# Two of four row pairs' products halved on GpSimd before VectorE's reduction, with other slots in the step

## The chip, the cores and the metric

One Trainium2 chip, all 8 cores. Every core gets the whole batch and makes 8 of the 64 output channels, so the cores run the same program on rolled channels and exchange nothing. The metric is the device time of the slowest core in microseconds (us).

## The reference

The input is 32 images of 64 channels, 56 by 56, in float32. What is computed is

```
x = x + dynamic_conv(groupnorm(x))      # 3x3, its weights made per image: sigmoid(kern . cog_weight) * weight
x = x + relu(batchnorm(deform_conv(groupnorm(x))))
```

The deformable convolution takes 27 maps from a 3x3 convolution (9 row offsets, 9 column offsets, 9 masks), samples the image bilinearly at nine shifted points for each pixel, weighs each by sigmoid(mask), and sums over channels and taps. The batch norm needs the mean over all images, so the last step comes after the last image.

## The kernel before

The 32 images are worked through as 16 pairs (two images side by side on the partitions), each pair in 7 bands of 8 rows. `steps()` (L237) lists 133 steps (q, b): q from -3 to 15, b from 0 to 6. A step does the sampling of band b of pair q and, for later ones, what these need: the column tents and row tents of the next band (g1), the offset convolution of the band after it (g2), the dynamic convolution of pair q+2, the second norm's chunks of pair q+1 (`NORM2`, at b = 2, 4, 5, 6) and the first norm's of q+2 and q+3 (`NORM1`, at b = 3, 6, 0, 1), and small chains for the dynamic weights.

Within a step each engine walks its own list in order, and most of its entries hang on a slot h from 0 to 7 (constants at L92 to L110, such as `OFFSETS_AT`). Slots are no common clock: engines meet through semaphores alone. The rows of a band are four row pairs rp = 0 to 3. For row pair rp:

- TensorE, slots 2rp and 2rp+1: `sample` (L567) makes nine taps' values in four PSUM banks `Vs`, two to a row pair. A row pair's banks come free when VectorE has weighed the row pair two before it.
- VectorE, the same slots: `weigh` (L1033) multiplies each of two image rows' values, 8 channels by 54 terms (9 taps by 6 source rows), with the row weights `wy` into `prod`, which holds two row pairs; `total` (L1048) sums the 54 terms of each of 16 outputs into `yp`.

Other entries that the change touches. VectorE: `row_offsets` opens the step (it waits for ScalarE's `masks`, which waits for TensorE's `turn_offsets`, slot `TURN_AT`); `residual` (`RESIDUAL_AT`) adds the convolution to x; `row_tents` (`ROW_TENT_AT`) writes `wy` after ScalarE's `row_distance`; `offsets` (`OFFSETS_AT`) reads the offset convolution into `om` and `omx`; `gate` and `dyn_split` (steps 5 and 6) make the dynamic weights `sig` and `dw`. GpSimd has one list in this order: `mask_rows` (L1273) multiplies `wy` with the mask, for the next band; `b_low` (L1253) makes the low halves of the second norm's chunk, for two images, each after ScalarE's high half `b_high` (slots `B_HIGH_AT`); `offset_low` (L1265) makes the low halves of the offsets after ScalarE's `offset_high`; `a_low` (L1241) those of the first norm. TensorE's `spread` (L555, slots `SPREAD_AT`) of the next step starts with a wait for `offset_low`, ahead of that step's second sampling half. SP's queue moves windows of `asp` and `bsp`, 4 DMAs each to a step, and the `om` tile.

Of the kernel before, what the change touches and what calls it, by code (L numbers as in the profile page):

```python
# [11 lines left out]
ALU = mybir.AluOpType  # L12
AX = mybir.AxisListType
# [9 lines left out]
BANDS = H // BAND  # L23
BPX = BAND * W
RPS = BAND // 2
PX2 = 2 * W
BLK = W // 2
BC = 32
# [4 lines left out]
TAPS = 9  # L33
SPAN = 6
# [18 lines left out]
ONE_ROW, PX_ROW = CH, CH + 1  # L53
TAP_PAIRS = ((0, 1), (2, 3), (4, 5), (6, 7), (8,))
# [37 lines left out]
SPREAD_AT = {1: 0, 2: 1, 3: 2, 4: 3, 7: 4}  # L92
DIST_AT = {1: 0, 2: 1, 3: 2, 4: 3, 7: 4}
ROW_DIST_AT, ROW_TENT_AT, OFFSETS_AT, OFFSET_HIGH_AT, TURN_AT = 2, 1, 4, 7, 6
Z_OUT_AT = (1, 4)
RESIDUAL_AT = (0, 0, 1, 0, 0, 0, 0)
NORM1_AT, A_HIGH_AT = 3, (4, 7)
NORM2_AT, B_HIGH_AT = 0, (3, 6)
SIGMOID_AT = (3, 4)
GATE_AT, SPLIT_AT = 0, 3  # L100
SMALL_AT = (2, 4)
KERNELS_AT = 2
SCALE_AT = 4
OFF_TAPS = ((), (), (0, 3), (1, 4, 6, 2), (5, 7, 8), (), (), ())
EARLY_CONV_TAPS = ((0,), (3,), (1,), (4, 6), (2,), (5,), (7,), (8,))
CONV_TAPS = ((), (), (), (), (), (0, 3, 1), (4,), (6, 2, 5, 7, 8))
Z_AT = (1, 3)
STATS1 = ((0, 5), (0, 6), (0, 7), (1, 1), (1, 3), (1, 5), (1, 6))
NORM1 = {3: (3, 0), 6: (3, 1), 0: (2, 2), 1: (2, 3)}
NORM2 = {2: (1, 0), 4: (1, 1), 5: (1, 2), 6: (1, 3)}  # L110
# [7 lines left out]
def last_band(c):  # L118

    return min(BANDS - 1, CROWS * (c + 1) // BAND)  # L120

# [6 lines left out]
def build(nc, x, fc1t, fc2t, fc2b, cogt, w0t, wofft, boff, w1t, bias1, gamma, beta,  # L128
          ident_d, grp_d, sel_d, sel_all_d, ramp_d, rows_d, mix_d, tap_rows_d, image_rows_d, out):
    with ExitStack() as ctx:  # L130
# [6 lines left out]
        def sem(name):  # L137
# [54 lines left out]
        xn2 = sb("xn2", [128, CPX])  # L192
        bsp = sb("bsp", [128, 2, PADH, BW], F16)
# [31 lines left out]
                 "d_pe dist_a xw_a v_pe prod_v y_v yt_pe ysb_a sty_v bn_v bn_pe bn_a f_a f_v "  # L225
# [20 lines left out]
        def is_pair(q):  # L246
            return 0 <= q < PAIRS
# [45 lines left out]
        def two_blocks(rows):  # L293

            return bass.AP(rows.tensor, rows.offset,
                           [rows.ap[0], [W, CROWS], [XOFF[1] - XOFF[0], 2], [1, BC]])
# [587 lines left out]
        def _(dve):  # L884
# [163 lines left out]
            def total(q, b, rp):  # L1048
                n = RPS * (BANDS * q + b) + rp
                dve.wait_ge(s["prod_v"], 2 * n + 2)  # L1050
                if q >= 2 and b == 0 and rp == 0:
                    dve.wait_ge(s["yt_pe"], q - 1)
                v.tensor_reduce(yp[:, q % 2, RPS * b + rp, :, :],  # L1053
                                prod[:, n % 2, :, :, :], AX.X, ALU.add)\
                    .then_inc(s["y_v"], 1)
# [28 lines left out]
            for q, b, g1, g2 in steps():  # L1084
# [5 lines left out]
                for h in range(2 * RPS):  # L1090
# [17 lines left out]
                    if is_pair(q) and h % 2:  # L1108
                        total(q, b, h // 2)
# [128 lines left out]
        def _(pool):  # L1238
# [14 lines left out]
            def b_low(q, c):  # L1253
                i = CHUNKS * q + c
                at = slice(1 + c * CROWS, 1 + (c + 1) * CROWS)
                for img in range(2):
                    lo = 64 * img
                    pool.wait_ge(s["b_hi"], 2 * i + img + 1)
                    gp.tensor_tensor(bsp[64 - lo:128 - lo, img, at, 1:1 + 2 * BC].rearrange("p r (b w) -> p r b w", b=2),  # L1259
                                     two_blocks(xn2[lo:lo + 64, :]),  # L1260
                                     bsp[lo:lo + 64, img, at, 1:1 + 2 * BC].rearrange("p r (b w) -> p r b w", b=2),
                                     ALU.subtract).then_inc(s["b_lo"], 1)
                    pool.wait_ge(s["b_lo"], 2 * i + img + 1)
# [16 lines left out]

            gp.memset(woff2[:, :, :, :], 0.0)
# [5 lines left out]
            for q, b, g1, g2 in steps():  # L1287
                if g1 is not None:
                    mask_rows(g1)
                if b in NORM2 and is_pair(q + NORM2[b][0]):  # L1290
                    b_low(q + NORM2[b][0], NORM2[b][1])
                if g2 is not None:
                    offset_low(g2)
                if b in NORM1 and is_pair(q + NORM1[b][0]):
                    a_low(q + NORM1[b][0], NORM1[b][1])
# [49 lines left out]
```

## Time and profile before

| | us |
|---|---|
| median of 3 runs | 1786.46 (1766.69 to 1790.67) |
| the profiled execution, its own time | 1780.6 |
| its span on the slowest core (core 0) | 1778.8 |
| PE busy | 1587.4 (89%) |
| DVE (VectorE) busy | 1501.1 (84%) |
| ACT (ScalarE) busy | 1306.1 (73%) |
| POOL (GpSimd) busy | 699.3 (39%) |

VectorE weighs the first sampled values at 130.6 us and sums the last at 1753.4 us; between them lie 112 sampling steps, behind them the batch norm and the output. Two engines are near full, so the shares alone do not tell which one a step waits for. Matmul ends are modelled: a busy PE can hide waits of some tenths of a microsecond.

### The profile page before, as it was taken

What the parts mean: (1) busy time and instruction counts of PE and PEld (TensorE: products, weight loads), DVE (VectorE), ACT (ScalarE), POOL (GpSimd) and SP (SyncE); (2) the same over time, 40 slices, a digit from 0 to 9 for tenths busy, and PEclk for the clock granted to TensorE, in tenths of its full rate; (3) what the DMA queues carried; (4) which work ended last, traced back from release to release, by engine and by line L of the source; (5) the groups of instructions that cost most, each with busy time, mean ns of one, the idle gap of its engine ahead of it and who ended that gap; (6) DMA issues with size and microseconds to landing.
All of it is one profiled execution on the core that took longest, in us unless ns stands there. A gap on an engine that the chain in (4) does not pass through costs nothing. (4 is left out here: it accounts for less than half of the span.)

```text
span 1778.8 us, 111771 instructions; the slowest of 8 cores (1738.8 to 1778.8 us)
## 1 busy us (share of the span) xinstructions
PE 1587.4 (89%) x50342; PEld 1127.5 (63%) x50342; DVE 1501.1 (84%) x2743; ACT 1306.1 (73%) x2280; POOL 699.3 (39%) x601
## 2 busy tenths in 40 slices
PE   4879999899899999989898999999999999988873
PEld 2447676666666666666666666666666667666653
DVE  5549898889898898988888988899989888888875
ACT  4377687788777887777777777788788778667653
POOL 6263344335433443433443344344434444323310
PEclk9777889999999999999999999999999999999985
DMA  5142232322323232322323223232322322221122
GB/s 161 36 112 83 60 96 65 100 55 81 93 66 94 67 102 61 92 76 69 89 65 99 54 76 95 60 100 63 107 56 78 96 65 73 69 50 57 48 75 91
DMA packets 113401, 139.41 MB, mean 78 GB/s; under 512 B 27345, under 2 KB 101521, under 8 KB 110869
## 3 DMA queue, kind: packets, MB, share of 16 engines
q1 hardware_dynamic: 112917, 132.19, 26.8%
q8 instruction: 398, 6.52, 1.6%
q14 instruction: 86, 0.70, 0.1%
HBM read 30.27 MB, written 44.96 MB: 42 GB/s over the span
## 5 line engine op out<-in xcount | busy, mean ns | idle before, releaser
L586 PE MATMUL Vs<-z,xw 32*56 32x48 f32 x32256 | 648.4, 218 | 68.6 <-issue 55.8
L586 PEld LDWEIGHTS Vs<-z,xw 32*56 32x56 f32 x32256 | 528.5, 131 | 269.7 <-issue 222.2
L1044 DVE TENSOR_TENSOR prod<-Vs,wy 120x432 f32<-120x432 f32 x896 | 508.1, 598 | 83.2 <-PE Vs L586 81.7
L1053 DVE TENSOR_REDUCE yp<-prod 120x16 f32<-120x864 f32 x448 | 471.0, 1051 | 11.6
L794 ACT ACTIVATE dist<-Db 128x448 f32<-128x448 f32 (+1 forms) x560 | 279.5, 499 | 189.4 <-PE Db L563 186.1
L494 PE MATMUL Cv<-asp,dw 128*64 128x448 f16 x2520 | 356.8, 375 | 16.0 <-DVE xa L974 4.2
L802 ACT ACTIVATE xw<-dist 128x448 f32<-128x448 f32 (+1 forms) x560 | 302.3, 540 | 17.8
L1259 POOL TENSOR_TENSOR bsp<-xn,bsp 64x896 f16<-64x896 f32 x128 | 233.0, 1820 | 203.6 <-ACT bsp L740 203.4
L1277 POOL TENSOR_TENSOR wy<-wy,mask 120x432 f32<-120x432 f32 x112 | 106.3, 949 | 408.1 <-issue 257.3
L1248 POOL TENSOR_TENSOR asp<-xn,asp 64x784 f16<-64x784 f32 x128 | 207.5, 1621 | 133.9 <-ACT asp L734 127.8
L525 PE MATMUL Ob<-bsp,woff 128*32 128x224 f16 x5376 | 231.1, 270 | 29.4 <-issue 27.8
L1269 POOL TENSOR_TENSOR oh<-omx,oh 64x224 f16<-64x224 f32 x224 | 135.8, 606 | 287.0 <-ACT oh L763 273.4
L563 PE MATMUL Db<-oh,sel 128*64 128x224 f16 x2016 | 206.8, 275 | 10.3 <-POOL oh L1269 8.3
L494 PEld LDWEIGHTS Cv<-asp,dw 128*64 128x64 f16 x2520 | 143.8, 112 | 109.2 <-issue 29.1
L525 PEld LDWEIGHTS Ob<-bsp,woff 128*32 128x32 f16 x5376 | 133.0, 96 | 56.5 <-issue 36.5
L740 ACT ACTIVATE bsp<-xa,bi,sc 64x896 f16<-64x896 f32 x128 | 144.3, 1128 | 1.7
L763 ACT ACTIVATE oh<-omx 64x224 f16<-64x224 f32 x224 | 86.7, 387 | 64.9 <-DVE omx L1012 60.7
L734 ACT ACTIVATE asp<-xa,bi,sc 64x784 f16<-64x784 f32 x128 | 132.1, 1032 | 1.7
L494 PE MATMUL Cv<-awin,dw 128*64 128x448 f16 x630 | 123.1, 375 | 0.0
L563 PEld LDWEIGHTS Db<-oh,sel 128*64 128x64 f16 x2016 | 79.8, 111 | 64.6 <-issue 36.6
L525 PE MATMUL Ob<-bwin,woff 128*32 128x224 f16 x1344 | 95.4, 268 | 1.3 <-issue 1.3
L540 PE MATMUL Zp<-w,bsp 128*64 128x72 f16 x3584 | 86.8, 203 | 5.6 <-issue 5.6
(134 smaller groups left out, 1611.9 us busy)
## 6 DMA issues: line engine op xcount, KB each, us to landing
bwin<-bsp SPq DMA_DIRECT2D x448, 66.0 KB, 2.3
awin<-asp SPq DMA_DIRECT2D x448, 58.0 KB, 2.1
xa<-in_x SPq DMA_DIRECT2D x16, 1568.0 KB, 8.0
x<-xn SPq DMA_DIRECT2D x64, 392.0 KB, 3.5
offsets<-om SPq DMA_DIRECT2D x112, 112.0 KB
x_own<-xa SPq DMA_DIRECT2D x128, 24.5 KB
xa<-x_own SPq DMA_DIRECT2D x4, 784.0 KB, 9.6
out<-last_mem SPq DMA_DIRECT2D x8, 392.0 KB, 4.0
```

The source lines that it names most:

```text
L494: last = mm(bank[64 * i:64 * i + 64, 0:BPX], dw[:, q % 2, i, part, k * C:(k + 1) * C], pixels, start=(k + part == 0), stop=(k == TAPS - 1 ...
L525: last = mm(Ob[at:at + 32, 0:GPX], woff2[:, i, k, :] if paired else woff[:, k, part, :], pixels, start=(k + part == 0), stop=(k == TAPS - ...
L563: last = mm(Db[64 * i:64 * i + 64, GPX * n:GPX * n + GPX], sel[:, k, :], oh[:, g % 2, i, :], start=True, stop=True)
L586: last = mm(dst.rearrange("p (o k r) -> p o k r", o=OWN, k=TAPS)[:, :, k, :], xw[at:at + BC, g % 2, k, PXB * rp:PXB * rp + PXB], z[at:at + ...
L740: f(bsp[lo:lo + 64, img, 1 + c * CROWS:1 + (c + 1) * CROWS, 1:1 + 2 * BC].rearrange("p r (b w) -> p r b w", b=2), two_blocks(xa[lo:lo + 64 ...
L794: f(dist[:, d % 3, :, :].rearrange("p a n -> p (a n)")[:, 0:n], Db[:, 0:n], ACT.Abs).then_inc(s["dist_a"], 1)
L802: f(xw[:, g % 2, first:first + n, :], dist[:, d % 3, 0:n, :], ACT.Relu, scale=-1.0, bias=1.0)\
L1044: v.tensor_tensor(prod[:, n % 2, i, :, :], Vs[u % 4][0:PXP, 0:m * OWN].rearrange("p (o m) -> p o m", o=OWN), wy[:, g % 2, 2 * rp + i, :, : ...
L1053: v.tensor_reduce(yp[:, q % 2, RPS * b + rp, :, :], prod[:, n % 2, :, :, :], AX.X, ALU.add)\
L1248: gp.tensor_tensor(asp[64 - lo:128 - lo, img, at, 1:1 + W], norm1_out(q, c)[lo:lo + 64, :].rearrange("p (r w) -> p r w", w=W), asp[lo:lo + ...
L1259: gp.tensor_tensor(bsp[64 - lo:128 - lo, img, at, 1:1 + 2 * BC].rearrange("p r (b w) -> p r b w", b=2), two_blocks(xn2[lo:lo + 64, :]), bs ...
L1269: gp.tensor_tensor(oh[64 - lo:128 - lo, g % 2, i, :], omx[lo:lo + 64, :], oh[lo:lo + 64, g % 2, i, :], ALU.subtract).then_inc(s["oh_lo"], 1)
```

## The change

Row pairs 0 and 2 (`HALVED`) get a new step on GpSimd: once both rows are weighed, `halve` adds the second 27 terms of each output onto the first 27, in place, and VectorE's `total` then sums 27 terms instead of 54. `total` of row pair 0 waits for it and moves behind the weighing of row pair 1; that of row pair 2 behind row pair 3. On GpSimd the two halvings stand behind `mask_rows` and between the two images of `b_low`. A good twenty slots of other entries move too.

```diff
+HALVED = (0, 2)
-SPREAD_AT = {1: 0, 2: 1, 3: 2, 4: 3, 7: 4}
-DIST_AT = {1: 0, 2: 1, 3: 2, 4: 3, 7: 4}
-ROW_DIST_AT, ROW_TENT_AT, OFFSETS_AT, OFFSET_HIGH_AT, TURN_AT = 2, 1, 4, 7, 6
-Z_OUT_AT = (1, 4)
-RESIDUAL_AT = (0, 0, 1, 0, 0, 0, 0)
-NORM1_AT, A_HIGH_AT = 3, (4, 7)
-NORM2_AT, B_HIGH_AT = 0, (3, 6)
+SPREAD_AT = {1: 0, 2: 1, 3: 2, 4: 3, 6: 4}
+DIST_AT = {1: 0, 2: 1, 3: 2, 4: 3, 6: 4}
+ROW_DIST_AT, ROW_TENT_AT, OFFSETS_AT, OFFSET_HIGH_AT, TURN_AT = 1, 0, 5, 7, 7
+Z_OUT_AT = (2, 3)
+RESIDUAL_AT = (0, 3, 0, 0, 0, 0, 0)
+NORM1_AT, A_HIGH_AT = 3, (4, 5)
+NORM2_AT, B_HIGH_AT = 0, (3, 4)
-GATE_AT, SPLIT_AT = 0, 3
-SMALL_AT = (2, 4)
+GATE_AT, SPLIT_AT = 0, 2
+SMALL_AT = (2, 3)
-SCALE_AT = 4
-OFF_TAPS = ((), (), (0, 3), (1, 4, 6, 2), (5, 7, 8), (), (), ())
+SCALE_AT = 3
+OFF_TAPS = ((), (), (0,), (3, 1, 4, 6, 2, 5), (7, 8), (), (), ())
-Z_AT = (1, 3)
+Z_AT = (0, 3)
...
+def halved(n):
+    return sum(n // RPS + (n % RPS >= rp) for rp in HALVED)
...
+                m = TAPS * SPAN
+                if rp in HALVED:
+                    dve.wait_ge(s["half_p"], halved(n))
+                    m //= 2
                 v.tensor_reduce(yp[:, q % 2, RPS * b + rp, :, :],
-                                prod[:, n % 2, :, :, :], AX.X, ALU.add)\
+                                prod[:, n % 2, :, :, 0:m], AX.X, ALU.add)\
...
                     if is_pair(q) and h % 2:
-                        total(q, b, h // 2)
+                        if h // 2 - 1 in HALVED:
+                            total(q, b, h // 2 - 1)
+                        if h // 2 not in HALVED:
+                            total(q, b, h // 2)
...
+            def halve(q, b, rp):
+                n = RPS * (BANDS * q + b) + rp
+                pool.wait_ge(s["prod_v"], 2 * n + 2)
+                m = TAPS * SPAN // 2
+                gp.tensor_tensor(prod[:, n % 2, :, :, 0:m], prod[:, n % 2, :, :, 0:m], prod[:, n % 2, :, :, m:2 * m], ALU.add)\
+                    .then_inc(s["half_p"], 1)
+                pool.wait_ge(s["half_p"], halved(n))
...
                 if g1 is not None:
                     mask_rows(g1)
+                if is_pair(q):
+                    halve(q, b, HALVED[0])
                 if b in NORM2 and is_pair(q + NORM2[b][0]):
-                    b_low(q + NORM2[b][0], NORM2[b][1])
+                    b_low(q + NORM2[b][0], NORM2[b][1], 0)
+                if is_pair(q):
+                    halve(q, b, HALVED[1])
+                if b in NORM2 and is_pair(q + NORM2[b][0]):
+                    b_low(q + NORM2[b][0], NORM2[b][1], 1)
                 if g2 is not None:
                     offset_low(g2)
```

## Rows read from the trace of the kernel before

**Rows 1.** Busy us and instructions by engine, one pair's seven steps (then PEclk, DMA share, GB/s).

```profile
856.39:876.03 19.64, 15.89 (x501) 11.24 (x492) 13.83 (x29) 13.10 (x22) 6.39 (x7) 0.91 0.38 119
876.03:889.90 13.87, 13.87 (x484) 10.03 (x476) 13.70 (x26) 11.85 (x23) 6.18 (x6) 1.00 0.34 70
889.90:904.40 14.50, 12.22 (x388) 8.70 (x388) 13.99 (x28) 11.11 (x19) 6.54 (x6) 1.00 0.25 71
904.40:919.00 14.60, 14.05 (x486) 10.44 (x486) 11.31 (x23) 11.51 (x20) 3.31 (x4) 1.00 0.17 43
919.00:932.27 13.27, 13.13 (x436) 9.24 (x437) 11.69 (x20) 10.77 (x21) 7.89 (x7) 1.00 0.26 75
932.27:946.33 14.06, 13.83 (x446) 9.43 (x440) 13.81 (x25) 10.29 (x19) 5.80 (x5) 1.00 0.31 84
946.33:961.15 14.82, 12.99 (x458) 9.44 (x461) 13.37 (x25) 12.50 (x21) 6.52 (x6) 1.00 0.26 73
```

**Rows 2.** Groups of instructions by shape, VectorE: count, busy us, mean ns, idle before.

```profile
L1044 DVE TENSOR_TENSOR prod<-Vs,wy 120x432 f32<-120x432 f32 x896 | 508.1, 598 | 83.2 <-PE Vs L586 81.7 <-issue 0.3
L1053 DVE TENSOR_REDUCE yp<-prod 120x16 f32<-120x864 f32 x448 | 471.0, 1051 | 11.6
...
L1012 DVE TENSOR_SCALAR omx<-om 128x224 f32<-128x224 f32 x112 | 43.6, 390 | 3.8
...
L1023 DVE TENSOR_REDUCE far<-Ob 120x1 f32<-120x144 f32 x112 | 33.4, 298 | 0.0
```

**Rows 3.** The same groups on GpSimd (POOL).

```profile
L1259 POOL TENSOR_TENSOR bsp<-xn,bsp 64x896 f16<-64x896 f32 x128 | 233.0, 1820 | 203.6 <-ACT bsp L740 203.4
...
L1269 POOL TENSOR_TENSOR oh<-omx,oh 64x224 f16<-64x224 f32 x224 | 135.8, 606 | 287.0 <-ACT oh L763 273.4
L1277 POOL TENSOR_TENSOR wy<-wy,mask 120x432 f32<-120x432 f32 x112 | 106.3, 949 | 408.1 <-issue 257.3 <-DVE wy L1030 150.8
```

**Rows 4.** Who waited for whom, whole span: total us, times, longest us.

```profile
DVE prod L1044 <- PE Vs L586: 81.7, 83, 4.1
...
PE Vs L586 <- issue: 55.8, 58, 4.3
...
DVE kcur L944 <- PE Cv L456: 38.2, 14, 3.5
```

**Rows 5.** TensorE in order of time: start us, us, what; step 5 of that pair.

```profile
931.81 0.73 PE L586 MATMUL Vs<-z,xw 32*56 32x48 f32 x40
...
945.28 0.73 PE L586 MATMUL Vs<-z,xw 32*56 32x48 f32 x40
945.95 0.38 PE L563 MATMUL Db<-oh,sel 128*64 128x224 f16 x4
```

**Rows 6.** VectorE in order of time, the same step.

```profile
935.88 0.38 DVE L1030 TENSOR_SCALAR wy<-rel 120x432 f32<-120x432 f32 x1
...
938.29 1.05 DVE L1053 TENSOR_REDUCE yp<-prod 120x16 f32<-120x864 f32 x1
939.26 1.17 DVE L958 CAST dw<-sig 128x576 f16<-128x576 f32 x1
...
942.10 1.11 DVE L1044 TENSOR_TENSOR prod<-Vs,wy 120x432 f32<-120x432 f32 x2
```

**Rows 7.** GpSimd in order of time, the same step.

```profile
936.39 0.95 POOL L1277 TENSOR_TENSOR wy<-wy,mask 120x432 f32<-120x432 f32 x1 [4.31 <-issue]
938.29 1.81 POOL L1259 TENSOR_TENSOR bsp<-xn,bsp 64x896 f16<-64x896 f32 x1 [0.95 <-ACT bsp L740]
942.37 1.83 POOL L1259 TENSOR_TENSOR bsp<-xn,bsp 64x896 f16<-64x896 f32 x1 [2.26 <-ACT bsp L740]
944.28 1.29 POOL L1269 TENSOR_TENSOR oh<-omx,oh 64x224 f16<-64x224 f32 x2
```

**Rows 8.** VectorE and GpSimd in a later step 2, in order of time.

```profile
1108.94 1.81 POOL L1259 TENSOR_TENSOR bsp<-xn,bsp 64x896 f16<-64x896 f32 x1 [2.57 <-ACT bsp L740]
...
1109.22 1.66 DVE L1012 TENSOR_SCALAR omx<-om 128x224 f32<-128x224 f32 x1
```

More of the change, by code:

```diff
@@ L224, in build @@
                  "off_pe om_v omx_v oh_a oh_lo z_pe z_a pt_pe rel_v mask_a far_v abs_a tent_v wy_p "
-                 "d_pe dist_a xw_a v_pe prod_v y_v yt_pe ysb_a sty_v bn_v bn_pe bn_a f_a f_v "
+                 "d_pe dist_a xw_a v_pe prod_v half_p y_v yt_pe ysb_a sty_v bn_v bn_pe bn_a f_a f_v "
                  "far_max far_pe general_v fx_ld x1_there "
@@ L1251, in a_low, with b_low @@
                     pool.wait_ge(s["a_lo"], 2 * i + img + 1)
-            def b_low(q, c):
+            def b_low(q, c, img):
                 i = CHUNKS * q + c
                 at = slice(1 + c * CROWS, 1 + (c + 1) * CROWS)
[L1256 to L1263, printed above, removed]
+                lo = 64 * img
+                pool.wait_ge(s["b_hi"], 2 * i + img + 1)
+                gp.tensor_tensor(bsp[64 - lo:128 - lo, img, at, 1:1 + 2 * BC].rearrange("p r (b w) -> p r b w", b=2),
+                                 two_blocks(xn2[lo:lo + 64, :]),
+                                 bsp[lo:lo + 64, img, at, 1:1 + 2 * BC].rearrange("p r (b w) -> p r b w", b=2),
+                                 ALU.subtract).then_inc(s["b_lo"], 1)
+                pool.wait_ge(s["b_lo"], 2 * i + img + 1)
             def offset_low(g):
```

## Prediction

> **What bounds the kernel now.** The page's busy shares come first: PE 89%, DVE 84% of the span. Shares cannot say which engine a step waits for, so I cut one pair into its seven steps by the starts of VectorE's `row_offsets` [rows 1]. Steps 1, 2 and 5 are VectorE's: 13.70 of 13.87, 13.99 of 14.50 and 13.81 of 14.06 us busy. Step 6 is mostly its own too (13.37 of 14.82). Step 4 is TensorE's: 13.13 of 13.27 us, with VectorE busy only 11.69. Step 0 is neither's: 19.64 us with TensorE at 15.89 and VectorE at 13.83; the view of waits puts 55.8 us over the span on TensorE stopping with nothing visible to wait for [rows 4], 3.5 us a pair if it falls once in each of 16, and no slot touches that. Step 3 holds a wait of VectorE for the dynamic-weight matmul (38.2 us in 14 pairs, 2.7 each) [rows 4].
>
> So a faster VectorE pays only until TensorE's own work is reached. I take that floor from step 4: 13.1 us. From above it is bounded by 13.47 us, TensorE's step 5 from first sampling matmul to the next step's [rows 5].
>
> **The change, part by part.**
>
> *Shorter reductions.* Two rows of the same operation give the slope: 1051 ns for 864 terms, 298 ns for 144 [rows 2], so 1.046 ns a term, and 432 terms cost 1051 - 452 = 599 ns (ends 298 and 1051). Twice a step that is 0.90 us, over 112 steps 101 us of VectorE.
>
> *Two halvings on GpSimd.* Each adds 120x432 float32 onto 120x432. The mask row has the same shape: 949 ns; the line through 606 ns for 224 elements and 1820 ns for 896 gives 982 [rows 3]. I take 0.97 us; ends 0.61 and 1.82. GpSimd gets 1.94 us more a step; the fullest step of rows 1 had 7.89 of 13.27 us, so it has the time, and the question is what stands behind the halvings in its order.
>
> *VectorE's wait for the first half.* The mask started 0.13 us after the row tents had ended (936.26 to 936.39) and took 0.95 [rows 6, 7]. After the change the halving follows it: done about 0.13 + 0.95 + 0.1 + 0.97 = 2.15 us after the tents. VectorE has three weighings to do meanwhile, 0.55 each (a pair took 1.11 [rows 6]), so it waits 2.15 - 1.66 = 0.5 us at the sum of row pair 0. Other work covers it in steps 1, 5 and 6 (statistics, gate, split). Ends: 0, and 1.35 with a halving of 1.82. I take 0.3 on average.
>
> *The second half, and who stands behind it.* It waits for row pair 2's second weighing; the second image of `b_low`, then `offset_low`, then any `a_low` wait behind it. In the step shown the weighing ended at 943.21 [rows 6], `b_low` had already run from 942.37 to 944.20 and `offset_low` ended at 945.57, with TensorE reaching its spread at 945.95 [rows 5, 7]: 0.38 us of slack. After it, one shortened reduction lies ahead of that weighing, so it ends at 942.76; halving to 943.8, `b_low` (1.83) to 945.7, `offset_low` (1.29) to 947.1. TensorE's arrival moves to about 946.4, as the projection (28 matmuls; half a microsecond, my estimate from the 0.67 us from 945.28 to 945.95 for 40 sampling matmuls) now stands ahead of it in most steps. TensorE then waits 0.7 us, and the samplings queued behind the spread wait with it. It holds for the four steps with a `b_low`. Where VectorE is early (step 4) it is near 0; ends 0 and 2.8, average 0.4.
>
> *The lock between the two engines.* Row: a clamp (`omx`) that averages 390 ns took 1.66 us from 1109.22, ending at 1110.88, just after GpSimd's `b_low` had ended at 1110.75 [rows 2, 8]; the cast of the split took 1.17 and ended at 940.43 after a `b_low` that ended at 940.10 [rows 6, 7]. A reduction that ran beside that same `b_low` took its usual 1.05. The Trainium skill (SBUF — State Buffer, "Who interferes with whom") makes this an exclusive lock that VectorE's two-port forms and those with two SBUF inputs share with GpSimd, whole instructions long, while a reduction never contends; by that rule weighings (one input in PSUM) and sums go on beside the halvings, and the trace agrees.
>
> What meets a halving, then, is the split of steps 5 and 6, moved from slot 3 to 2: a cast and three subtractions, directly where the first halving and the first `b_low` now run. Before, it lost about half a microsecond to one `b_low`. After: between 0 and one halving plus one `b_low`, 0.97 + 1.81 = 2.8 us. Nothing excludes either end; I take half, 1.4. `omx` moves ahead of the second halving and cannot meet it.
>
> *Other slots.* Row distance and row tents come earlier; nothing waits for that but the mask. `dyn_weights`, the norm's small matmuls and the kernels move from slot 4 to 3, earlier by one spread, one sampling half and a few taps less eight taps' matmuls moved ahead: about a microsecond of step 3's 2.7 and some of step 0. The second high halves come sooner (slots 6 to 4, 7 to 5), which serves `b_low` and SP's windows; SP passes the same DMAs. `turn_offsets` goes behind the last convolution taps; `masks` then ends about when VectorE ends its sums: 0, or a few tenths. The residual of step 1 moves behind three weighings, still before TensorE's convolution slot.
>
> **The sum**, against the steps of rows 1 (us): step 0: -0.5 (small matmuls; the stop stays); step 1: 13.70 - 0.90 + 0.3 = 13.1, the floor: -0.8; step 2: 13.99 - 0.6 = 13.4, plus 0.5 for the chain to the spread: -0.6; step 3: -1.0; step 4: at the floor: -0.1; step 5: 13.81 - 0.9 + (1.4 - 0.5) + 0.5 = 14.3, +0.3; step 6 likewise +0.3. That is -2.4 a pair, over 14 pairs -34. In the last two pairs no convolution loads TensorE: 14 steps at -0.6, -8. The profiled execution's 1780.6 becomes 1739; the median shown stands 5.9 above that execution: **1744 us**, -2.4%.
>
> **The rivals.**
>
> 1. *The full gain.* The split slips past GpSimd, and waits for the halves are covered. Steps 1, 2, 5, 6 give 0.9 each, step 3 1.0, step 0 0.5, step 4 0.1: -5.2 by 14, and 14 at -0.9: -85, so about 1700. For it: VectorE fills its steps, and most `omx` rows near 390 ns were never blocked. Against: the floor at 13.1.
>
> 2. *Given back.* The split loses the whole 2.8 us twice a pair: each such step is 1.4 worse than in the sum, -2.4 + 2.8 = +0.4 a pair, -3 in all with the last pairs: about 1784, no change. For it: the moved split stands exactly between the two GpSimd entries.
>
> 3. *Slower: TensorE waits for `offset_low`.* If the split ends late, row pair 2 is late, the second halving too, and `b_low` and `offset_low` behind it; the next step's spread holds TensorE, whose samplings VectorE needs. From 2.8 us of spread wait in steps 5 and 6 (+2.7 each against the sum's steps) and 1.0 in steps 2 and 4: -2.4 + 5.4 + 1.6 = +4.6 a pair, +64, less 8: about 1842. It decides once `offset_low` ends more than about 1.5 us behind TensorE's arrival. For it: 0.38 us of slack now. Against: the second high half comes two slots sooner, and TensorE's own sampling paces row pair 2 (81.7 us of such waits [rows 4]).
>
> 4. *Moved work costs VectorE as much.* If every halving held VectorE for its whole time, a VectorE-bound step would give back 1.94 of GpSimd against 0.90 saved, +1.04: by 4 steps and 14 pairs and by the last 14 steps, +73, so about 1859. The 1.05 us reduction beside `b_low` speaks against it. The Trainium skill (Perfetto Trace Analysis, "Optimizing Scalar/DVE Operations") warns that moving work between these two engines might not help, as they share a read port; this rival is what that would be here.
>
> **Chances.** The forecast (1715 to 1775) has 0.45, of which 0.25 lies beyond 2% (below 1751) and 0.20 within; the full gain 0.22; given back 0.15; waiting TensorE 0.13; costly move 0.05. Two per cent is about what a measurement of this kernel can tell from no change. Faster 0.47, same 0.35, slower 0.18. Both ends of the range come from the rivals: 1685 leaves out a twentieth below, 1825 most of the last two rivals: 1685 to 1825. The forecast's own range is 1715 to 1775.
>
> **What would show it.** Reductions in two shapes, 0.60 and 1.05 us, and VectorE's busy time down by some 60 to 100 us; halvings of 0.95 to 1.0 us; a wait of VectorE's sum for GpSimd of a few tenths in steps 2 to 4; `dw` rows of the split up to 1.8 us long in steps 5 and 6; a wait of TensorE's spread for `oh` of tens of us in all, where hundreds would be rival 3; step 4 unchanged near 13.2. The forecast falls if the split is not held, if a halving takes nearer 1.8 us, or if TensorE's floor is not where step 4 puts it.

## The result, and the profile of the changed kernel

The changed kernel took **1840.52 us** (median of 3 runs, 1838.71 to 1844.63). Against the kernel before that is a ratio of 1.0385, 95% interval 1.0342 to 1.0429: slower, where 1744 us (faster) was forecast, and outside the range of 1685 to 1825. This ratio, like all that follow, leaves out executions that fell into a disturbed, slower state, so it can differ from that of two medians (here 1840.52 / 1786.46 = 1.030). Rival 3, TensorE waiting for `offset_low`, had put 1842 on it and a chance of 0.13. Its profiled execution took 1838.71 us.

From the page, busy us and instructions by engine (the first line of its first part):

```profile
PE 1617.9 (88%) x50342; PEld 1154.5 (63%) x50342; DVE 1413.9 (77%) x2743; ACT 1299.8 (71%) x2280; POOL 960.7 (52%) x825
```

VectorE did lose work: 1501.1 to 1413.9 us. The time got longer all the same. The same cut of pair 7 as in [rows 1], at the starts of `row_offsets` (columns as there):

```profile
882.09:901.87 19.78, 15.88 (x504) 11.44 (x494) 13.99 (x29) 12.60 (x21) 11.75 (x11) 0.91 0.37 120
901.87:914.89 13.02, 12.37 (x414) 8.78 (x412) 12.47 (x25) 10.45 (x21) 5.58 (x7) 1.00 0.31 62
914.89:928.40 13.51, 12.95 (x436) 9.47 (x440) 12.22 (x28) 12.65 (x21) 8.88 (x7) 1.00 0.29 82
928.40:943.68 15.28, 14.32 (x502) 10.70 (x496) 10.86 (x25) 10.33 (x20) 6.25 (x9) 1.00 0.18 45
943.68:957.88 14.20, 13.91 (x460) 9.81 (x453) 10.23 (x21) 10.81 (x21) 9.82 (x8) 1.00 0.25 71
957.88:973.59 15.71, 14.16 (x468) 9.83 (x458) 14.39 (x26) 10.35 (x19) 7.77 (x7) 1.00 0.25 71
973.59:990.37 16.78, 14.97 (x432) 10.62 (x436) 12.43 (x26) 13.69 (x22) 9.05 (x9) 0.80 0.23 65
```

The seven lengths add up to 108.28 us, against 104.76 in [rows 1]; over pairs 3 to 13 the mean pair is 106.3 against 102.8. In pair 7 steps 1 and 2 are shorter by 0.85 and 0.99 us; steps 3 to 6 are longer by 0.68, 0.93, 1.65 and 1.96. In the means of pairs 3 to 13, steps 1 and 2 are shorter by 0.4 and 1.1, and steps 3 to 6 longer by 0.9, 0.6, 1.3 and 1.8. The instruction counts warn against reading one step alone: step 4 now holds 460 matmuls, and 436 before. The cut is at an instruction of VectorE, and where VectorE stands to TensorE has moved; only the sum over a pair is free of that.

The groups of VectorE by shape (count, busy us, mean ns, idle before):

```profile
L1063 DVE TENSOR_REDUCE yp<-prod 120x16 f32<-120x864 f32 x224 | 233.3, 1041 | 0.0
L1063 DVE TENSOR_REDUCE yp<-prod 120x16 f32<-120x432 f32 x224 | 133.0, 594 | 14.8 <-POOL prod L1297 14.4
...
L971 DVE TENSOR_TENSOR dw<-sig,dw 64x192 f16<-64x192 f32 x64 | 44.0, 687 | 0.7
...
L964 DVE CAST dw<-sig 128x576 f16<-128x576 f32 x32 | 24.1, 753 | 0.2
```

and of GpSimd:

```profile
L1297 POOL TENSOR_TENSOR prod<-prod 120x432 f32<-120x432 f32 x224 | 250.8, 1120 | 436.8 <-DVE prod L1050 423.1 <-ACT oh L769 5.0
...
L1289 POOL TENSOR_TENSOR wy<-wy,mask 120x432 f32<-120x432 f32 x112 | 116.8, 1043 | 216.7 <-issue 152.1 <-DVE wy L1036 45.1 <-POOL asp L1261 19.4
```

The reduction of 432 terms is as forecast (594 ns, forecast 599). A halving takes 1.12 us, not 0.97. The waits over the whole span (total us, times, longest):

```profile
DVE prod L1050 <- PE Vs L592: 251.2, 236, 5.3
...
PEld Db L569 <- POOL oh L1281: 78.9, 63, 3.2
PE Db L569 <- POOL oh L1281: 70.8, 60, 3.1
...
ACT xn L734 <- POOL bsp L1271: 30.2, 15, 2.4
...
DVE yp L1063 <- POOL prod L1297: 14.4, 48, 0.3
```

TensorE's spread waits 70.8 us for `offset_low`, 8.3 before, and VectorE waits 251.2 us for sampled values, 81.7 in [rows 4]. VectorE's sums wait only 14.4 us for the halvings. So the new wait is not at the sum that the change made dependent on GpSimd; it is with what stands behind the halving in GpSimd's list. By step, the waits for `offset_low` lie ahead of the spread of step 6 (33.0 us), 3 (16.9), 5 (11.8) and 0 (8.1): each time behind a step that has a `b_low`.

**Steps 5 and 6 of pair 7**, in order of time (start us, us, what). VectorE:

```profile
963.43 0.90 DVE L964 CAST dw<-sig 128x576 f16<-128x576 f32 x1
964.36 2.64 DVE L971 TENSOR_TENSOR dw<-sig,dw 128x192 f16<-128x192 f32 x3
...
970.15 1.63 DVE L1050 TENSOR_TENSOR prod<-Vs,wy 120x432 f32<-120x432 f32 x3
```

GpSimd:

```profile
962.89 1.12 POOL L1297 TENSOR_TENSOR prod<-prod 120x432 f32<-120x432 f32 x1
964.61 1.81 POOL L1271 TENSOR_TENSOR bsp<-xn,bsp 64x896 f16<-64x896 f32 x1 [0.60 <-ACT bsp L746]
970.89 1.11 POOL L1297 TENSOR_TENSOR prod<-prod 120x432 f32<-120x432 f32 x1 [4.47 <-DVE prod L1050]
972.09 1.82 POOL L1271 TENSOR_TENSOR bsp<-xn,bsp 64x896 f16<-64x896 f32 x1
973.98 1.29 POOL L1281 TENSOR_TENSOR oh<-omx,oh 64x224 f16<-64x224 f32 x2
```

TensorE and ScalarE, each from its own view:

```profile
972.19 0.65 PE L546 MATMUL Zp<-w,bsp 128*64 128x72 f16 x28
975.32 0.38 PE L569 MATMUL Db<-oh,sel 128*64 128x224 f16 x4 [2.49 <-POOL oh L1281]
```

```profile
973.99 1.04 ACT L734 ACTIVATE xn<-xa,bi,sc 128x784 f32<-128x784 f32 x1 [2.11 <-POOL bsp L1271]
```

The three subtractions of the split take 2.64 us beside a `b_low`, 1.09 in the next step without one. Row pair 2 is weighed only at 970.7, 12.8 us into the step; in the step of [rows 6] it was 10.9. GpSimd, idle for 4.47 us until then, has the second halving, the second `b_low` and `offset_low` still to do, 4.2 us in a row. TensorE, done at 972.84, stands for 2.49 us, and ScalarE stands at the next norm chunk for 2.11 us because that waits for the same late `b_low`.

### The profile page after: what moved, and what is told of

It reads as the page before. It is cut to its first block and busy times, and to the rows that moved or that the text cites. A ratio compares the mean times of both kernels' runs of the same rounds, so it can differ in the third digit from the quotient of the medians.

```text
span 1836.9 us, 112429 instructions; the slowest of 8 cores (1813.2 to 1836.9 us)
## 1 busy us (share of the span) xinstructions
PE 1617.9 (88%) x50342; PEld 1154.5 (63%) x50342; DVE 1413.9 (77%) x2743; ACT 1299.8 (71%) x2280; POOL 960.7 (52%) x825
## 5 line engine op out<-in xcount | busy, mean ns | idle before, releaser
L1050 DVE TENSOR_TENSOR prod<-Vs,wy 120x432 f32<-120x432 f32 x896 | 523.9, 600 | 255.8 <-PE Vs L592 251.2
L592 PEld LDWEIGHTS Vs<-z,xw 32*56 32x56 f32 x32256 | 536.1, 133 | 209.8 <-issue 178.8
L1297 POOL TENSOR_TENSOR prod<-prod 120x432 f32<-120x432 f32 x224 | 250.8, 1120 | 436.8 <-DVE prod L1050 423.1
L1063 DVE TENSOR_REDUCE yp<-prod 120x16 f32<-120x432 f32 x448 | 348.0, 818 | 14.8 <-POOL prod L1297 14.4
L808 ACT ACTIVATE xw<-dist 128x448 f32<-128x448 f32 (+1 forms) x560 | 302.2, 540 | 17.8
L569 PE MATMUL Db<-oh,sel 128*64 128x224 f16 x2016 | 213.5, 283 | 84.5 <-POOL oh L1281 70.8
L1289 POOL TENSOR_TENSOR wy<-wy,mask 120x432 f32<-120x432 f32 x112 | 116.8, 1043 | 216.7 <-issue 152.1
L500 PEld LDWEIGHTS Cv<-asp,dw 128*64 128x64 f16 x2520 | 138.6, 113 | 102.8 <-issue 21.6
L531 PEld LDWEIGHTS Ob<-bsp,woff 128*32 128x32 f16 x5376 | 125.8, 98 | 36.9 <-issue 15.2
L787 ACT ACTIVATE mask<-Ob 120x72 f32<-120x72 f32 x112 | 25.8, 230 | 152.3 <-PE Ob L557 151.7
```

The source lines that it names most:

```text
L500: last = mm(bank[64 * i:64 * i + 64, 0:BPX], dw[:, q % 2, i, part, k * C:(k + 1) * C], pixels, start=(k + part == 0), stop=(k == TAPS - 1 ...
L531: last = mm(Ob[at:at + 32, 0:GPX], woff2[:, i, k, :] if paired else woff[:, k, part, :], pixels, start=(k + part == 0), stop=(k == TAPS - ...
L569: last = mm(Db[64 * i:64 * i + 64, GPX * n:GPX * n + GPX], sel[:, k, :], oh[:, g % 2, i, :], start=True, stop=True)
L592: last = mm(dst.rearrange("p (o k r) -> p o k r", o=OWN, k=TAPS)[:, :, k, :], xw[at:at + BC, g % 2, k, PXB * rp:PXB * rp + PXB], z[at:at + ...
L808: f(xw[:, g % 2, first:first + n, :], dist[:, d % 3, 0:n, :], ACT.Relu, scale=-1.0, bias=1.0)\
L1050: v.tensor_tensor(prod[:, n % 2, i, :, :], Vs[u % 4][0:PXP, 0:m * OWN].rearrange("p (o m) -> p o m", o=OWN), wy[:, g % 2, 2 * rp + i, :, : ...
```

## The experiments

The theory at the start: the second halving's place in GpSimd's list makes `offset_low` late. Its rivals were the moved slots by themselves, the lock at the split, and GpSimd's load whatever the order. All ratios are to the kernel before on the same chip, with 95% intervals.

| run | what | ratio |
|---|---|---|
| e1_slots | moved slots, no halving | 1.0245 (1.0207 to 1.0283) |
| e2_halves | halvings, old slots | 1.0548 (1.0503 to 1.0593) |
| e3_split | after, split back in slot 3 | 1.0306 (1.0260 to 1.0353) |
| e4_queue | after, both `b_low` ahead of the second halving | 1.0097 (1.0059 to 1.0134) |
| f1_slots2 | e1_slots, split and offsets back | 1.0212 (1.0157 to 1.0267) |
| f2_queue2 | e4_queue, split and offsets back | 1.0149 (1.0098 to 1.0200) |
| f3_early | old slots, row pairs 0 and 1 halved, early | 1.0263 (1.0208 to 1.0318) |
| f4_one | old slots, row pair 0 alone halved | 1.0027 (0.9990 to 1.0064) |
| g1_high | before, earlier second high halves alone | 1.0010 (0.9977 to 1.0043) |
| g2_order | before, TensorE's and ScalarE's order alone | 1.0130 (1.0094 to 1.0166) |
| g3_first | after without the second halving | 1.0197 (1.0123 to 1.0270) |
| g4_last | old slots, second halving behind `offset_low` | 1.0633 (1.0590 to 1.0677) |
| h2_both | g1_high and g2_order together | 1.0134 (1.0096 to 1.0172) |
| h3_e4order | e4_queue with TensorE's old order | 1.0443 (1.0411 to 1.0476) |
| h4_e4slots | e4_queue with all old slots | 1.0362 (1.0326 to 1.0399) |
| k1_fill | after, the stop of step 6 filled | 1.0428 (1.0390 to 1.0467) |
| k2_fillbefore | before, the same filler | 1.0266 (1.0228 to 1.0304) |

### The two parts of the change, each alone

`e1_slots` keeps the moved slots and halves nothing:

```diff
-HALVED = (0, 2)
+HALVED = ()
```

> The moved slots alone: nothing is halved, GpSimd has the kernel before's work, VectorE sums 54 terms everywhere. Theory (TensorE waits for offset_low because the second halving and a late split stand ahead of it): without halvings the wait of the spread for oh falls from 70.8 us to under 20, and the time lies at 1765 to 1805 us. Rival A (the slots themselves cost, as TensorE changes between kinds of matmul in a dearer order and turn_offsets comes last): most of the loss stays, 1820 to 1845 us. Rival B (GpSimd's added work holds VectorE): about the kernel before, 1775 to 1795.

It cost 2.45%: the slots alone are slower. The theory had the wait right (2.3 us of it are left) and the time wrong, which lies in the range of rival A. VectorE's busy time went up from 1501.1 to 1578.7 us, and its groups by shape show where:

```profile
L1018 DVE TENSOR_SCALAR omx<-om 128x224 f32<-128x224 f32 x112 | 70.8, 632 | 3.9
L971 DVE TENSOR_TENSOR dw<-sig,dw 64x192 f16<-64x192 f32 x64 | 55.7, 871 | 0.7
L964 DVE CAST dw<-sig 128x576 f16<-128x576 f32 x32 | 37.4, 1170 | 0.2
```

`omx` was 390 ns in [rows 2], the subtractions of 64x192 were 352, the cast 916: they now meet `b_low`. Of the 112 `omx`, 42 took over one and a half times the shortest (20 before), and each of them ran beside a `b_low`. In step 5 this sets the pace: VectorE is busy for 15.5 of 15.9 us (mean of pairs 3 to 13; 13.6 of 14.2 before), and TensorE's sampling waits 32.7 us over the span for VectorE to free its banks (5.1 before).

`e2_halves` is the reverse: after, with the slot constants of before.

> The halvings alone, with every slot as before. Theory: the second halving still stands ahead of the second b_low and offset_low, so the spread still waits, but the split, back in slot 3, meets GpSimd less: 1780 to 1820 us, waits of the spread for oh of 20 to 70 us. Rival A (slots): a gain, 1720 to 1760. Rival B (the halvings hold VectorE): 1830 or more, with oh waits small.

Halvings with the old slots cost 5.5%, more than with the new. TensorE's spread waited 107.9 us for `offset_low` and VectorE's sums 91.2 us for GpSimd, of which 86.3 at row pair 0. None of the three expectations had this: the theory's 1780 to 1820 us was missed, rival A's gain too, and rival B's time came with long waits for `oh`, not small ones. So the slots cost by themselves, and the halvings cost less with them than without: the two are not independent, and adding 2.45 and 5.5 would be wrong.

### The split, and the order of GpSimd's list

```diff
-GATE_AT, SPLIT_AT = 0, 2
+GATE_AT, SPLIT_AT = 0, 3
```

> The changed kernel with one slot put back: the split in slot 3. Theory: its three subtractions no longer meet the first b_low, so steps 5 and 6 lose 1 to 2 us each and the slow stretch of TensorE behind them shrinks: 1780 to 1815 us; the dw subtractions fall from 687 ns to near 360. If the lock on the split is no part of the loss: 1830 to 1850. Rival A: 1830 to 1850.

With the split back in its old slot, some 0.8% came back (1.0385 to 1.0306, with intervals that overlap), and the theory's 1780 to 1815 us was missed. The 64x192 subtractions were at 351 ns again, but the spread still waited as long (69.1 us on TensorE). By step, the wait ahead of step 6's spread fell from 33.0 to 17.8 us, as the theory had it, and the one ahead of step 0's rose from 8.1 to 22.4. The lock at the split decides in part where TensorE stops; of the time it is a small part.

```diff
                     b_low(q + NORM2[b][0], NORM2[b][1], 0)
-                if is_pair(q):
-                    halve(q, b, HALVED[1])
-                if b in NORM2 and is_pair(q + NORM2[b][0]):
                     b_low(q + NORM2[b][0], NORM2[b][1], 1)
+                if is_pair(q):
+                    halve(q, b, HALVED[1])
```

> The changed kernel with GpSimd's order changed in one place: both images of b_low ahead of the second halving, which then stands only ahead of offset_low. Theory: GpSimd was idle for 4.5 us in step 5 waiting for the second row pair, and b_low fills that; offset_low comes 1.9 us sooner in four steps, the spread's wait for oh falls from 70.8 to under 20 us, and the time to 1765 to 1805 us. Rival A: 1830 to 1850, the waits smaller but the time not. Rival B: 1830 or more.

This is the largest single effect: 1.0385 to 1.0097, some 50 us, from exchanging two entries of one list. The time lies in the theory's range; the wait fell less than it said. Its waits:

```profile
PEld Db L569 <- POOL oh L1281: 37.7, 53, 1.9
...
DVE yp L1063 <- POOL prod L1297: 33.9, 75, 1.8
...
PE Db L569 <- POOL oh L1281: 30.7, 48, 1.8
```

TensorE's wait falls from 70.8 to 30.7 us, VectorE's sums wait 33.9 instead of 14.4. Against e1_slots, the same slots without halvings, the two halvings now *gain* 1.4% (1.0097 / 1.0245 = 0.986), where in the order of after they lose 1.4% (1.0385 / 1.0245 = 1.014).

### Other mixes of slots and halvings

`f1_slots2` is e1_slots, and `f2_queue2` is e4_queue, each with two constants of VectorE back:

```diff
-ROW_DIST_AT, ROW_TENT_AT, OFFSETS_AT, OFFSET_HIGH_AT, TURN_AT = 1, 0, 5, 7, 7
+ROW_DIST_AT, ROW_TENT_AT, OFFSETS_AT, OFFSET_HIGH_AT, TURN_AT = 1, 0, 4, 7, 7
-GATE_AT, SPLIT_AT = 0, 2
+GATE_AT, SPLIT_AT = 0, 3
```

> The moved slots alone again (nothing halved), but the split back in slot 3 and the offsets back in slot 4. Theory L (the moved slots cost because they put VectorE's two-port and two-input forms beside GpSimd's b_low): omx falls from 632 to near 390 ns, the split's rows to those of the kernel before, and the ratio to the kernel before from 1.0245 to 0.995 to 1.010. Rival T (TensorE's own order of work in the moved slots is dearer): 1.015 to 1.025, with VectorE's busy time down but TensorE's stretches no shorter.

> The changed kernel with GpSimd's order mended (both b_low images ahead of the second halving), the split back in slot 3 and the offsets back in slot 4. Theory (offset_low's place in GpSimd's order and the lock are the two losses): ratio 0.975 to 1.005, waits of the spread for oh at 10 to 35 us. Rival T: 1.005 to 1.02. If the halvings themselves hold VectorE: 1.01 or more, with VectorE's rows beside a halving longer.

f1_slots2 is not separated from e1_slots (1.0212 and 1.0245), nor f2_queue2 from e4_queue. The long `omx` and `dw` rows stayed (632 and 669 ns in f1_slots2), as `b_low` still comes early; so this did not part the lock from TensorE's order.

`f3_early` takes the old slots, halves row pairs 0 and 1, and puts the first halving ahead of the mask; `f4_one` halves row pair 0 alone, ahead of the mask.

```diff
+HALVED = (0, 1)
+                if is_pair(q):
+                    halve(q, b, HALVED[0])
                 if g1 is not None:
                     mask_rows(g1)
+                if is_pair(q):
+                    halve(q, b, HALVED[1])
```

> Slots as in the kernel before; the halved row pairs are 0 and 1, both early in the step: GpSimd's order is first halving, mask, second halving, both b_low, offset_low, so nothing new stands between b_low and offset_low. VectorE's work is that of the changed kernel (27 terms in two of four sums). Theory: the saving shows where offset_low is not held: ratio 0.965 to 0.995, waits of the spread for oh at 10 to 30 us. If GpSimd's added time costs whatever its place: 1.02 or more.

> Slots as in the kernel before; only row pair 0 is halved, ahead of the mask on GpSimd. VectorE saves half of what the change saves, 50 us busy. Theory: 0.98 to 1.0, oh waits near those of the kernel before (about 10 to 20 us). If GpSimd's added time costs whatever its place: 1.01 or more.

f3_early hardly stops TensorE for `offset_low` (13.4 us) and is still 2.6% slower: VectorE's busy time is 1509.9 us, so all that the shorter sums saved (some 100 us) went back into blocked instructions, the 64x192 subtractions at 1250 ns and `omx` at 609. The blocked split stands in the steps that VectorE sets: it is busy for 15.42 of 16.05 us in step 5 and 15.78 of 16.15 in step 6 (means of pairs 3 to 13; 13.58 of 14.15 and 13.28 of 14.25 before). TensorE stops there too, 31.8 us at `turn_offsets`, for VectorE's late `offsets` (0.2 before). f4_one changes nothing (0.999 to 1.0064): VectorE's busy time falls by 9.7 us only, where 112 shorter sums save 50.

### What in the moved slots costs 2.45%

`g1_high` and `g2_order` put one group of constants each into the kernel before:

```diff
# g1_high
-NORM1_AT, A_HIGH_AT = 3, (4, 7)
-NORM2_AT, B_HIGH_AT = 0, (3, 6)
+NORM1_AT, A_HIGH_AT = 3, (4, 5)
+NORM2_AT, B_HIGH_AT = 0, (3, 4)
# g2_order: SPREAD_AT, DIST_AT, TURN_AT, Z_OUT_AT, SMALL_AT, SCALE_AT, OFF_TAPS and Z_AT of after
```

(`SCALE_AT` is a slot of VectorE's, for the scale of the norms; it goes with TensorE's small matmuls.)

> The kernel before, with two constants alone changed: the second high halves of the two norms come at ScalarE's slot 4 and 5 (B_HIGH_AT, A_HIGH_AT) instead of 6 and 7, so that GpSimd's second b_low runs earlier in the step. Nothing is halved. Theory (the lock): the second b_low then runs beside VectorE's omx and the split, and the moved slots' cost of 2 to 2.5% comes mainly from here: 1.01 to 1.025 of before, omx and dw rows mean 500 to 900 ns. Rival (TensorE's order costs it): 0.995 to 1.005.

> The kernel before, with TensorE's and ScalarE's slots of after alone (spread and distances of the last group, turn_offsets, the projection, the small matmuls, the scale, the offset convolution's taps); VectorE's own slots and the high halves stay. Nothing is halved. Theory (the lock pays for the moved slots): 0.99 to 1.005. Rival (TensorE's order costs it): 1.01 to 1.025, with VectorE's busy time as before and idle time ahead of a TensorE or VectorE group grown.

The earlier high halves alone cost nothing, but neither did they bring the lock about:

```profile
L1012 DVE TENSOR_SCALAR omx<-om 128x224 f32<-128x224 f32 x112 | 44.8, 400 | 3.9
```

The theory had 500 to 900 ns, so g1_high does not say what the lock costs. TensorE's and ScalarE's order alone cost 1.3%, with `omx` at 316 ns and the 64x192 subtractions at 351, neither held; only the cast was longer (1465 ns). My theory here (the lock pays for all of it) fell with that, and the rival held. In g2_order the spread already waits without any halving:

```profile
PE Db L563 <- POOL oh L1269: 32.6, 50, 3.2
```

8.3 us before. `h2_both` puts both groups together, to see whether they work on each other:

> The kernel before with TensorE's and ScalarE's slots of after and the earlier second high halves together; VectorE's own slots (row tents, offsets, split, residual) as before; nothing is halved. Theory (the two effects are independent, and VectorE's own slots, omx and the split beside b_low, cost the other 1%): 1.010 to 1.017. Rival (the earlier b_low and TensorE's order do it together): 1.019 to 1.026, with omx or dw rows as long as with all slots moved (omx 632 ns, dw 871 ns).

1.0134, in the theory's range and like g2_order alone, although VectorE's instructions are held nearly as long as in e1_slots:

```profile
L1012 DVE TENSOR_SCALAR omx<-om 128x224 f32<-128x224 f32 x112 | 60.5, 540 | 3.9
L965 DVE TENSOR_TENSOR dw<-sig,dw 64x192 f16<-64x192 f32 x64 | 54.1, 845 | 0.7
```

VectorE was busy for 1549.5 us here, 48 more than before and 37 more than in g2_order (1512.5), and the kernel took no longer. That does not make the held instructions free: with the earlier `b_low`, `offset_low` comes earlier too, the spread's wait fell from 32.6 to 2.2 us, and the gain and the loss may cancel. Against g2_order, h2_both is longer by 1.4 us in step 2 and by 1.1 in step 5, where VectorE is busy for 1.2 us more in each, and shorter by 2.7 in step 0 (means of pairs 3 to 13). Nor is the waiting spread what the order costs, or not all of it: here the wait is gone and 1.3% are still lost. What e1_slots has beyond h2_both (1.0245 against 1.0134) are VectorE's own slots, row tents, offsets, split and residual, and ScalarE's row distance. Which of them costs the last 1.1% was not tried one by one; f1_slots2 leaves most of it with row distance, row tents and residual, within its interval.

### The second halving, left out and moved last

`g3_first` is after without the second halving; `g4_last` has the old slots and the second halving behind `offset_low`:

```diff
# g4_last
                 if g2 is not None:
                     offset_low(g2)
+                if is_pair(q):
+                    halve(q, b, HALVED[1])
```

> The kernel after with the second halving left out (row pair 2 is summed over 54 terms by VectorE, in its old place); the first halving and all moved slots stay. Theory (the second halving's place ahead of b_low and offset_low makes the spread wait): the waits of TensorE for oh fall from 79 and 71 us to under 20, and the time to 1.01 to 1.025 of before, that of the slots alone. Rival (the first halving behind the mask pushes GpSimd's list late all by itself): the waits stay above 50 us and the time above 1.03.

> The slots of before, both halvings, and the second one behind offset_low in GpSimd's list, where no wait of TensorE stands behind it. Theory (offset_low behind the second halving was what made halvings with the slots of before cost 5.5%): the waits of TensorE for oh are back near 10 us each, VectorE's sum of row pair 2 waits for GpSimd instead (some 50 to 100 us in all), and the time is 0.99 to 1.02 of before. Rival (the shared lock and GpSimd's load, whatever the order): above 1.03.

g3_first did what the theory said: 2.3 us of waits for `offset_low`, and 1.0197. g4_last refuted its simple form. TensorE waited 7.6 us for `offset_low`, and the time was the worst of all, 1.0633:

```profile
DVE yp L1063 <- POOL prod L1297: 198.5, 167, 3.1
```

Of these 198.5 us, 93.0 are at the sum of row pair 2, the last but one of its step, with everything of the next step behind it; in e2_halves, with the same slots and the halving ahead of `b_low`, they were 4.9. The other 105.5 are at row pair 0, which waited 86.3 in e2_halves already. TensorE also stops 43.2 us at `turn_offsets` for VectorE's `offsets` (5.9 in e2_halves). A halving at the end of GpSimd's list takes a wait from TensorE and gives it to VectorE.

### Do the halvings need the new slots?

`h3_e4order` is e4_queue with TensorE's and ScalarE's order of before (the constants of g2_order); `h4_e4slots` is e4_queue with all slots of before.

> The kernel after, with both b_low images ahead of the second halving (as in e4_queue, 1.010 of before) and with TensorE's and ScalarE's slots of before; the earlier high halves and VectorE's own slots of after stay. Theory (TensorE's order costs its 1.3% here too): 0.990 to 1.003, the first version not slower than before. Rival (the halvings need the new order, since offset_low comes later): 1.015 to 1.04, with TensorE's waits for oh above 50 us each.

> Both halvings with all slots of before, and both b_low images ahead of the second halving, which still stands ahead of offset_low. Theory (GpSimd's order was worth 2.9% with the slots of after, so about as much here): 1.02 to 1.035, TensorE's waits for oh near 70 us each. Rival (with the old slots the second b_low comes so late, its high half at slot 6, that the second halving behind it is later still): 1.05 or more, with VectorE's sums waiting over 150 us for GpSimd.

Neither beat the kernel before. In h3_e4order the spread's wait stayed small (27.6 us on TensorE), so the rival's mechanism is not there, and the time (1.0443) lies above even its range. The new stop was one that neither text named:

```profile
PE Ob L557 <- DVE om L1013: 55.4, 68, 1.3
```

`turn_offsets` at slot 6 waits for VectorE's `offsets`, which after has at slot 5, not 4: the two constants belong together. In h4_e4slots both waits are there, 76.4 us of TensorE for `offset_low` and 134.9 us of VectorE's sums for GpSimd, 101.0 of them at row pair 0: the old slots make row tents, mask and first halving late. GpSimd's order is worth something with these slots too (1.0548 in e2_halves, 1.0362 here, just above the theory's range). The moved slots are what the halvings need; they cost 2.45% first, and the halvings give back 1.4% at best of what was tried.

### Is it the granted clock?

After the stop in pair 7 the clock that TensorE was granted fell. Three stretches of step 6 of after (columns as in [rows 1]; PEclk is the third number from the end):

```profile
973.59:976.30 2.71, 0.94 (x36) 0.65 (x36) 1.97 (x5) 1.58 (x2) 1.52 (x3) 1.00 0.30 67
976.30:984.00 7.70, 7.66 (x204) 5.49 (x208) 6.13 (x12) 6.74 (x12) 3.77 (x3) 0.56 0.23 75
984.00:990.37 6.37, 6.37 (x200) 4.49 (x196) 4.34 (x10) 5.37 (x9) 3.76 (x4) 1.00 0.20 52
```

0.56 is mostly the lower of the two levels, 1.2 GHz. At that share 7.70 us hold, by my estimate, 3.4 us less of TensorE's time than at 2.4 GHz, and step 6 is 2.0 us longer than before: the clock looked like half of the answer. `k1_fill` keeps TensorE at work through the stop, on projection matmuls done five times over; `k2_fillbefore` adds the same to the kernel before, where the projection stands behind the spread.

```diff
-                for r in range(ZG):
+                for _ in range(5 if q and j == 0 else 1):
+                    for r in range(ZG):
...
```

> The kernel after with the 28 projection matmuls that stand right ahead of step 6's stop for offset_low done five times over, with the same operands into the same place: about 4 x 0.65 = 2.6 us of TensorE work in each of 15 pairs that nothing needs, where TensorE stood for some 2.5 us. Theory (the granted clock falls because of the stop, and what it loses lengthens the step): step 6 keeps a granted clock near 1.00, its period falls from 16.1 to 14 to 15 us, and the time to 1.018 to 1.03 of before, although work was added. Rival (the stop alone costs, the clock is no limit there): the same time as after, 1.034 to 1.043.

> The kernel before with the same four extra rounds of projection matmuls in step 6, where TensorE does not stop ahead of them. Theory and rival alike: 2.6 us more in a step whose TensorE has about 1 us to spare, 15 times: 1.6 to 2.6 us each, 24 to 39 us, 1.013 to 1.022 of before. It says what the filler costs where it fills nothing.

Step 6 of pair 7 in k1_fill:

```profile
974.78:991.56 16.78, 14.21 (x498) 10.29 (x495) 12.70 (x26) 13.58 (x22) 10.23 (x11) 1.00 0.25 70
```

Clock 1.00 over the whole step instead of 0.80, and its length is 16.78 us, the same as in after (over pairs 3 to 13 the clock of step 6 is 0.98 instead of 0.86, its length 16.77 instead of 16.04). The time is 1.0428, not below after, as the rival said. So the low clock went with the stop, and no time came back in this run. That does not price the clock, because the filler is work of its own and brought stops of its own, in which TensorE waited for nothing visible: 87.7 us over the span, 50.7 in after. In pair 7 TensorE began the step's last spread 10.8 us after the step's start, 12.3 in after, and lost that lead behind it, ahead of one sampling matmul:

```profile
987.82 0.20 PE L593 MATMUL Vs<-z,xw 32*56 32x48 f32 x1 [1.31 <-issue]
```

Taken off whole, the 37 us of added stops would leave 1.022, which is what the theory expected, and 1.6% below after. So the runs show no gain from the clock, and what it costs by itself stays open, up to some 1.6% by this estimate. k2_fillbefore cost 2.7%, more than both had expected (1.3 to 2.2%): extra matmuls where no stop is are paid in full, and somewhat above their 2.6 us.

## Why the prediction was wrong

**What held.** The shorter sums (0.594 us each), the shape of the lock and what it hits, sums waiting little for the first half, and steps 1 and 2 taken together, as far as a cut at VectorE's marks can tell (-1.5 us in the means of pairs 3 to 13, for -1.4). Rival 3 named the stop that the trace shows. That its price came out as well (1842 forecast, 1840.52 measured) is luck: it put the whole loss on waits of the spread, 7.6 us a pair (2.8 in two steps and 1.0 in two), where 4.4 were measured, and e1_slots loses 2.45% with hardly any of them. Its sum also has a slip: 2.8 us of wait against the 0.5 already counted is +2.3 a step and not +2.7, which makes about 1831.

**The step that failed: "the second half, and who stands behind it".** It had the weighing of row pair 2 end 0.45 us *earlier* than before, because one shortened sum less lay ahead of it, and from that a wait of TensorE of 0.7 us, entered as 0.5 in three steps: 1.5 us a pair. Measured, that weighing ends 12.5 us into step 5, where it was 10.8 (means of pairs 3 to 13), and the stops come to 70.8 us, 4.4 a pair. Behind steps 2 and 4 the stop is near the forecast (1.1 and 0.7 us a pair); behind step 5 it is 2.3. There, in pair 7, the split ahead of the weighing was held for 2.0 us (0.90 + 2.64 against 0.45 + 1.09), the weighing ended 1.9 us later than in [rows 6], and the wait behind it was 2.49 us. Two terms of the sum met in one step, the split's 1.4 and the spread's 0.7, and I added them as if each stood alone; the first moves the start of the second. Rival 3 said this in its first sentence, and its own "0.38 us of slack now" was the warning. But the late split is not the whole of it: with the split back in slot 3 (e3_split) the weighing still ends 11.6 us into step 5, and the stops are as long in all (69.1 us). Why row pair 2 is late there too, the runs do not show. What they do show is the price of the halving's place ahead of `b_low` and `offset_low`: 2.9% (e4_queue).

**Slots costed at nothing or as a gain.** The prediction took 1.0 us out of step 3 and 0.5 out of step 0 for earlier small matmuls, and named TensorE's other moves only for what they help. e1_slots measured +2.45% with no halving at all, and g2_order +1.3% for TensorE's and ScalarE's order alone. This is the larger part of what the changed kernel lost, and no rival carried it. Whoever moves twenty slots of a list that was in balance should keep a term for the order itself, with bounds on both sides.

**The floor of TensorE.** I read 13.1 us off step 4 of [rows 1]. That row counts 436 matmuls and the same step in after 460 in 13.91 us: between VectorE's marks, a part of the step's matmuls had fallen into the neighbouring step. A step's length between marks of one engine is no floor of another engine unless the instruction count is that of a whole step. The stops with nothing visible to wait for were misplaced too: put whole into step 0 with 3.5 us a pair, they are 3.1 us a pair in the kernel before (pairs 3 to 13), and 1.6 of them lie in step 0.

**The split's lock, sized roughly right.** Forecast 1.4 us in each of steps 5 and 6, 2.8 a pair. Measured 2.0 in step 5 and none in step 6 of pair 7. Over the span the rows of the 32 splits come to 80.9 us, 65.2 before: 0.5 us more for each, where the sum had 0.9. The Trainium skill (SBUF — State Buffer, "Who interferes with whom") gives the exclusive lock that VectorE's forms with two SBUF inputs share with GpSimd, and that reductions never contend; the traces agree (2.64 us beside a `b_low`, 1.09 without, and sums of 594 ns on average). What the split's place is worth here e3_split says: some 0.8%.

**The halving** took 1.12 us for 0.97, 0.3 us a step more on GpSimd; small beside the rest.

**What stays open.** What TensorE's and ScalarE's order costs its 1.3% for is not shown; the spread's wait is gone in h2_both, and the 1.3% stay. The last 1.1% of the slots (row distance, row tents, offsets, split, residual) is not put down to one of them. In k1_fill a gain from the clock could hide behind the filler's own stops. No version faster than the kernel before was found; f4_one and g1_high equal it.

## What to carry to other kernels

Work handed to a second engine is paid by what stands behind it in that engine's list: write down for each entry behind it who waits for it and with how much slack, and put the new entry, which waits for a late input, behind those that don't, as far as the one who waits for the new entry has slack: moved to the very end (g4_last) it held VectorE instead. Then check that the delays you add one by one don't meet in the same step, where one moves the start of the other. And measure moved slots apart from the new work: here they cost 2.45% by themselves, which hid that the halvings, on these slots and in the right order, gain 1.4%.

## What the hardware showed that was not expected

- Two inputs from the same tile, one of them overwritten: 120x432 added in place took 1120 ns on GpSimd, where the mask's product of the same shape took 949 before ([rows 3]) and 1043 now. The halving also works on runs of 27 values; which of the two makes it longer, no run shows.
- After a stop of 2.49 us TensorE's granted clock was 0.56 over the next 7.7 us, and 1.00 again after it; kept busy through the same place by matmuls that nothing needs, it stayed at 1.00, and the step read was no shorter (16.78 us), with new stops in it.
- GpSimd comes in between VectorE's instructions one by one: `b_low` started at 964.61, inside a row of three subtractions, and the row took 2.64 us instead of 1.09. The second subtraction alone was held, for 2.00 us; the first and the third took 0.36 and 0.35.
